# GpSimd's order ahead of each attention: all parts of q and k before the copy of the first values

**Profile.** One profiled execution on the slowest core, in us unless ns is written; L12 is line 12 of the kernel. 1 busy time (PEld: TensorE's weight loads), 2 busy tenths in 40 slices (PEclk: granted clock), 3 DMA queues, 4 the chain that ended last, 5 costly groups with the idle time before them and its releaser, 6 DMA issues. The chain is left out here.

```text
span 4306.3 us, 84555 instructions
## 1 busy us (share of the span) xinstructions
PE 4053.8 (94%) x32618; PEld 1633.7 (38%) x32618; DVE 3174.7 (74%) x4240; ACT 3054.5 (71%) x5269; POOL 269.1 (6%) x695
## 2 busy tenths in 40 slices
PE   6899998999997999998899998979999997999999
PEld 3233336545563232324333334632232333333346
DVE  6899974431036999996699996159999966999960
ACT  2899991211113999997499996129999973999961
POOL 1100000000002000000200000020000003000000
PEclk9999998999998999999899999989999998999999
DMA  2000000010001000000000001010000001000000
GB/s 69 12 20 17 16 21 26 0 49 10 1 0 28 17 14 18 18 13 9 19 20 17 16 16 37 0 28 13 18 18 17 14 1 26 16 21 16 16 22 20
DMA packets 87678, 78.62 MB, mean 18 GB/s; under 512 B 42516, under 2 KB 75749, under 8 KB 87276
## 3 DMA queue, kind: packets, MB, share of 16 engines
q1 hardware_dynamic: 86316, 72.12, 7.2%
q10 hardware_dynamic: 960, 1.10, 0.2%
HBM read 27.30 MB, written 2.10 MB: 7 GB/s over the span
## 5 line engine op out<-in xcount | busy, mean ns | idle before, releaser
L844 DVE TENSOR_REDUCE L3sat_mx<-L3sat_ring 128x2 f32<-128x1024 f32 x512 | 589.7, 1218 | 44.9 <-PE L3sat_ring L635 40.3
L844 DVE TENSOR_REDUCE L2sat_mx<-L2sat_ring 128x2 f32<-128x1024 f32 x512 | 589.7, 1218 | 44.8 <-PE L2sat_ring L635 40.2
L743 ACT ACTIVATE L3sat_p<-L3sat_s,L3sat_alpha 128x512 f32<-128x512 f32 x1024 | 611.4, 709 | 14.9 <-PE L3sat_s L657 9.7
L743 ACT ACTIVATE L2sat_p<-L2sat_s,L2sat_alpha 128x512 f32<-128x512 f32 x1024 | 611.4, 709 | 14.9 <-PE L2sat_s L657 9.7
L844 DVE TENSOR_REDUCE L3cat_mx<-L3cat_ring 128x2 f32<-128x802 f32 x512 | 477.2, 987 | 47.8 <-PE L3cat_ring L635 41.8
L844 DVE TENSOR_REDUCE L2cat_mx<-L2cat_ring 128x2 f32<-128x802 f32 x512 | 477.2, 987 | 46.9 <-PE L2cat_ring L635 40.9
L844 DVE TENSOR_REDUCE L0at_mx<-L0at_ring 128x2 f32<-128x802 f32 x512 | 477.2, 987 | 46.8 <-PE L0at_ring L635 40.6
L743 ACT ACTIVATE L3cat_p<-L3cat_s,L3cat_alpha 128x512 f32<-128x512 f32 (+1 forms) x832 | 496.2, 697 | 9.9 <-PE L3cat_s L657 9.3
L743 ACT ACTIVATE L2cat_p<-L2cat_s,L2cat_alpha 128x512 f32<-128x512 f32 (+1 forms) x832 | 496.2, 697 | 9.8 <-PE L2cat_s L657 9.2
L743 ACT ACTIVATE L0at_p<-L0at_s,L0at_alpha 128x512 f32<-128x512 f32 (+1 forms) x832 | 496.0, 696 | 9.1 <-PE L0at_s L657 8.5
L668 PE MATMUL L3sat_acc<-L3sat_p,L3sat_v 128*32 128x256 f32 x4096 | 328.0, 392 | 12.6 <-ACT L3sat_o_t L735 10.9
(11 more groups left out here) (524 smaller groups left out, 5062.5 us busy)
## 6 DMA issues: line engine op xcount, KB each, us to landing
L2sat_k<-L2s_part SPq DMA_DIRECT2D x93, 64.0 KB, 2.3
L3sat_k<-L3s_part SPq DMA_DIRECT2D x93, 64.0 KB, 2.3
L0at_k<-L_part SPq DMA_DIRECT2D x93, 50.0 KB, 2.2
L2cat_k<-L2c_part SPq DMA_DIRECT2D x93, 50.0 KB, 2.2
L3cat_k<-L3c_part SPq DMA_DIRECT2D x93, 50.0 KB, 2.2
L_w<-in_L_xcond_e_w SPq DMA_DIRECT2D x3, 1536.0 KB, 12.7
L0at_q<-L_part SPq DMA_DIRECT2D x189, 16.0 KB, 1.8
L2sat_q<-L2s_part SPq DMA_DIRECT2D x189, 16.0 KB, 1.8
```

The costliest lines, as they stand in the source:

```text
L743: nc.scalar.activation(b.p[0:rows, tile_at % PB, u, :], b.s[0:rows, unit % 3, :], ACT.Exp, scale=b.alpha[0:rows, 2:3]).then_inc(s.probs, 1)
L844: nc.vector.tensor_reduce(b.mx[:, gr.job % 2, gr.at:gr.at + gr.count], b.ring[:, gr.bank:gr.bank + gr.count, 0:WIDE], AX.X, ALU.max).then_ ...
```

**Starting point.**

| what | value |
|---|---|
| time, median of 3 | 4298.64 us (4294.79 to 4299.1) |
| the profiled execution's own time | 4308.06 us |
| its span | 4306.3 us |
| PE busy | 4053.8 us (94%) |
| DVE busy | 3174.7 us (74%) |
| ACT busy | 3054.5 us (71%) |
| POOL busy | 269.1 us (6%) |

**Task.**

```
q = (xq @ Wq + bq).reshape(B, Lq, nh, dh)          # nh 16, dh 16
kv = (xkv @ Wkv + bkv).reshape(B, Lkv, 2, nh, dh)
k, v = kv[:, :, 0], kv[:, :, 1]
scores = jnp.einsum('bqhd,bkhd->bhqk', q, k) / jnp.sqrt(jnp.float32(dh))
attn = jax.nn.softmax(scores, axis=-1)
out = jnp.einsum('bhqk,bkhd->bqhd', attn, v).reshape(B, Lq, H)
```

**Modification.** GpSimd used to cut four blocks (6 to 9), then wait until the last tile of values was evacuated, copy the values of head 0, and cut blocks 10 to 15 behind that. Now it cuts all ten blocks first, each as soon as it is evacuated, and then waits for the last values and copies those of head 0 and head 1. The instructions are the same ones; nothing is changed on the other engines.

```
@@ -583,12 +583,10 @@
                 nc.gpsimd.tensor_tensor(b.mparts[:, :, 1, :], b.mscaled[:, :, :], b.mparts[:, :, 0, :], ALU.subtract).then_inc(s.split, 1)
                 pool.wait_ge(s.split, 2 * j + 2)
 
-            for i in range(EARLY, FIRST):
+            for i in range(EARLY, 2 * HALF):
                 split_block(i)
             pool.wait_ge(s.evac, 1 + max(at for at, (kind, _) in enumerate(pieces) if kind == "value"))
             values(0)
-            for i in range(FIRST, 2 * HALF):
-                split_block(i)
             values(1)
             for j in range(1, JOBS):
                 split_max(j)
```

**Effect.** Faster: a run takes 1.2% less time than it did.

| | before | changed |
|---|---|---|
| time, median | 4298.47 us (4294.79 to 4299.1, 4 runs) | 4243.79 us (4241.63 to 4249.3, 4 runs) |
| ratio | 1 | 0.9876 (95%: 0.986 to 0.9891) |
| span of the profiled execution | 4306.3 us | 4247.5 us |
| PE busy | 4053.8 us | 4048.7 us |
| DVE busy | 3174.7 us | 3174.6 us |

The kernel became faster by 1.24%, some 53 us by the ratio (47 to 60). No engine has less work: the busy times differ by at most 5.1 us. What went is standing still.

What follows compares the result with a forecast made beforehand. The prediction took the kernel to be bound by GpSimd where the change acts, though busy for 6% of the span. It summed 56.5 + 6 = 62.5 us, so 4298.6 - 62.5 = 4236 us, range 4229 to 4244.

Steps and rivals of the forecast that it cites:

- main term: End of all five attentions' leads: ScalarE's wait for GpSimd's last block, 56.5 us in sum, nearly all of it goes.
- second term: Behind each lead the clock holds at 2.4 GHz without the idle stretch: about 1.2 us per attention, 6 in sum.
- The wait beneath: End of the leads: no other wait hides beneath ScalarE's, since scores were already made, so nearly all 56.5 us goes.
- The rival: In each lead, GpSimd's moved 11 us holds up VectorE's reductions; time 4299 to 4303 us; chances within 0.2% 0.02, slower 0.01.

**Why the prediction was right in its main term and wrong in the second.**

The forecast was 4236 us, 62.5 us less than before: 56.5 for ScalarE's wait for GpSimd and 6 for a clock that would hold. Measured were 4243.79 us and a ratio of 0.9876, which is 4245 us on the 4298.64 us of before: past the forecast's high end of 4244, which had counted the second term as nothing at worst (that sum gives 4242.1). L0, L2c and L3c below are the attentions over the context, L2s and L3s those over x itself.

- **The main cause, right.** ScalarE's exponentials of an attention overwrite the tile from which GpSimd cuts q and k, so they wait for GpSimd's last block. Six blocks were queued behind the last tile of values and held ScalarE up for 10.8 to 12.0 us there, in each of five attentions; TensorE stood still with it for 11.5 to 13.0 us, the table load included. Cut as they come, they are done before the last values, and the idle time before the first exponentials fell from 56.5 to 2.7 us. With three of the six blocks left behind the values it was 31.5 us, 6.3 us in each attention, and the time lay between the two (0.9955 of before, against 0.9876).
- **The wait beneath, mis-sized by 2.7 us.** The forecast said that no other wait hides beneath, since the scores were made early. But the first score can only be made when the last values are evacuated; ScalarE now waits 0.55 us for it, and the table load is issued behind this wait, not during it. So 53.8 us went, not 56.5.
- **The step that failed: "I expect the clock to hold at 2.4 GHz", counted at 6 us.** TensorE has run out of space for scores while ScalarE loads the exponential's table (1283 ns), so it still pauses for 1.26 us (1.35 in L3c, 1.49 in L2s and L3s) behind the last values. In L0, L2c and L3c the granted clock was then at 0.50 (1.2 GHz) for about 10 us, in L2s and L3s for some 3 and 7 us. From the first exponential to the second job's maxima the five attentions took 62.3 us, 41.0 of them at 0.50, after 60.1 and 39.8 before: the term was +2.2 us in the profiled executions, not -6. The 2.2 us can be scatter between executions; the time at 0.50, which the forecast wanted gone, plainly stayed. The wrong thought was that the clock falls only because the pause is long, 11 to 13 us. With an exponential of a 128x1 tile at the head of each attention, so that the table is loaded early and this pause is gone, the clock held in four of five attentions, that stretch fell to 51.6 us with 10.2 at 0.50, and the kernel took 4233.7 us. There the term has the forecast's sign and is larger, -8.5 us.
- **The rival, wrong.** It said that GpSimd's moved work, running beside VectorE's reductions, would hold them up for its own length. From the first evacuated block to the last evacuation the five leads took 248.2 us before and 247.3 after, where the rival has 55 us more; in the three other kernels they took 238 to 239 us, with the blocks moved and without, so some 9 us are scatter that the change has no part in. In L0's lead the reductions of 128x802 beside the moved blocks took 992 ns in the mean, and 990 in the kernel before with GpSimd idle; GpSimd's subtraction took 1.156 us after 1.154. The Trainium skill, "GPSIMD Engine Reference", section "Specifications", has GpSimd sharing its SBUF interfaces with VectorE, in contention with instructions of VectorE that have two SBUF inputs or a 2-port mode. VectorE's work beside the moved blocks is almost all reductions from PSUM with one input, and the trace shows no such contention; it does not test the other forms.

The sum of the two measured terms, -53.8 and +2.2, is -51.6 us; the timed ratio says -53 (-60 to -47), which leaves nothing to explain but is too wide to fix the second term by itself. Open is why L0's clock fell even without the pause: its fall with the pause is then no evidence on the pause.

**What to carry to other kernels.**

An engine that is busy for 6% of the span can be the one that everything waits for, because an in-order queue puts work whose inputs are long ready behind a wait for something later; order such a queue by when the inputs arrive. When a wait is taken away, read what its engine does next, and ask what that does to the others: here a table load of 1.28 us, hidden in size by a wait of 11 us, cost 10.7 us in the stretches behind it in the profiled executions, where TensorE ran 31 us more at half its clock, beside the 6.4 us of its own length. Count nothing for a clock that should hold while any pause of TensorE is left; without one it held in four places of five here.

**What the runs showed of the hardware.**

- A pause of TensorE of 1.26 us in L2c and 1.35 us in L3c, behind 13 to 14 us in which it was all but fully busy, was followed by 10.2 us at a granted clock of 0.50, and one of 1.49 us in L2s and L3s by 3.4 and 6.8 us. With the pause gone the same places ran at 1.00 (first exponential to second maxima in L2c: 8.8 us instead of 12.7). In L0 the clock fell for 10.2 us with the pause and without it.
- The same edit, the table load moved out of the way, was worth 14 us by the ratios (0.9876 to 0.9844; about 4 to 23) where it closed TensorE's pause and nothing measurable (0.9997, 0.9988 to 1.0007) where a pause of 11 to 12 us stayed.
- The table load sits behind the wait of the first instruction that needs it, and took 1283 ns each time. The Trainium skill, "ScalarE: Activation LUTs", section "What ACT_TABLE_LOAD costs", gives 1283 ns too, which the trace agrees with. That section of the Trainium skill adds a drain of about 1380 ns to each switch; in the changed kernel the exponential begins 1.30 us after the load (107.00 to 108.30), and the load 0.54 us after the last evacuation, so no such drain is seen here.
